# One PSUM bank instead of two for three of the four products of an expert block

### Which function is being tuned?

```python
probs = softmax(x @ router_w.T)
rw, sel = top_k(probs, 4)
rw = rw / sum(rw)
def body(acc, expert):
    gw, uw, dw, e = expert
    w_tok = sum(where(sel == e, rw, 0.0))
    h = silu(x @ gw.T) * (x @ uw.T)        # 256 -> 96 features
    y = h @ dw.T                           # 96 -> 256 features
    return acc + w_tok[:, None] * y
```

### Which lines change?

The transposed rows go to bank 0 for every block (before: 0 and 1 in turn), the transposed gated rows to bank 4 (before: 4 and 5), the expert outputs to bank 6 (before: 6 and 7). Gate and up keep banks 2 and 3. The three waits of TensorE ahead of these writes now ask for one eviction more each. Buffers in SBUF stay as they were.

```diff
@@ -1273,7 +1273,7 @@
                     if has(i, 0):
                         dve.wait_ge(xeT_done, i + 1)
                         wait(dve, gu_done, i - 1)
-                        dve.tensor_copy(xeT[:, q % 2, :, :].rearrange("p k t -> p (k t)"), bank[q % 2][:, 0:D])\
+                        dve.tensor_copy(xeT[:, q % 2, :, :].rearrange("p k t -> p (k t)"), bank[0][:, 0:D])\
                             .then_inc(xeT_evac, 1)
                         wait(dve, y_stored[k], 16 * uses(j, q))
                         dve.tensor_scalar(dest[:, k:k + 1], xe[:, k, D + 1:D + 2].bitcast(I32), skip_id[:, bass.ds(i, 1)],
@@ -1336,13 +1336,13 @@
                     if has(i, 2):
                         act.wait_ge(hhT_done, i - 1)
                         wait(act, ye_done, i - 3)
-                        act.activation(hhT[:, p2, :], bank[4 + p2][0:I, 0:P], ACT.Copy).then_inc(hhT_evac, 1)
+                        act.activation(hhT[:, p2, :], bank[4][0:I, 0:P], ACT.Copy).then_inc(hhT_evac, 1)
                     if has(i, 3):
 
                         k3 = (q - 3) % SLOTS
                         act.wait_ge(ye_done, i - 2)
                         act.wait_ge(dest_ready, i - 2)
-                        act.activation(ye[:, k3, :], bank[6 + p1][:, 0:D], ACT.Copy, scale=xe[:, k3, D:D + 1])\
+                        act.activation(ye[:, k3, :], bank[6][:, 0:D], ACT.Copy, scale=xe[:, k3, D:D + 1])\
                             .then_inc(ye_ready, 1)
 
                 def store(s, m):
@@ -1381,9 +1381,9 @@
                     p0, p1 = q % 2, (q - 1) % 2
                     if has(i, 0):
                         pe.wait_ge(xe_loaded[q % SLOTS], 16 * (uses(j, q) + 1))
-                        wait(pe, xeT_evac, i - 1)
+                        wait(pe, xeT_evac, i)
                         for kt in range(KT):
-                            ins = pe.transpose(bank[p0][:, kt * P:(kt + 1) * P],
+                            ins = pe.transpose(bank[0][:, kt * P:(kt + 1) * P],
                                                xe[:, q % SLOTS, kt * P:(kt + 1) * P], ident[:, :])
                         ins.then_inc(xeT_done, 1)
                     if q == 0 and not (isinstance(j, int) and j == 0):
@@ -1400,12 +1400,12 @@
                         known += experts_from(i)
                     if has(i, 2):
                         pe.wait_ge(hh_ready, i - 1)
-                        wait(pe, hhT_evac, i - 3)
-                        pe.transpose(bank[4 + p0][0:I, 0:P], hh[:, p0, :], ident[:, :]).then_inc(hhT_done, 1)
+                        wait(pe, hhT_evac, i - 2)
+                        pe.transpose(bank[4][0:I, 0:P], hh[:, p0, :], ident[:, :]).then_inc(hhT_done, 1)
                     if has(i, 3):
                         pe.wait_ge(hhT_evac, i - 2)
-                        wait(pe, ye_ready, i - 4)
-                        pe.matmul(bank[6 + p1][:, 0:D], hhT[:, p1, :],
+                        wait(pe, ye_ready, i - 3)
+                        pe.matmul(bank[6][:, 0:D], hhT[:, p1, :],
                                   dw_sb[:, bass.ds(known[q - 3 + FETCH], 1), :].rearrange("p a f -> p (a f)"),
                                   start=True, stop=True).then_inc(ye_done, 1)
 
```

### What did one profiled run look like?

How to read it: one execution, slowest core, us unless ns; L and a number is a source line. 1 busy time by engine, 2 the same in 40 slices (tenths; PEclk the granted TensorE clock), 3 DMA queues, 4 the chain that set the end, 5 groups by cost and what they waited for, 6 DMA issues and landing times. The chain is left out here.

```text
span 617.3 us, 12850 instructions
## 1 busy us (share of the span) xinstructions
PE 468.1 (76%) x2700; PEld 381.5 (62%) x2701; DVE 393.7 (64%) x1390; ACT 298.8 (48%) x951; POOL 330.9 (54%) x332
## 2 busy tenths in 40 slices
PE   4887998879987995730006899997989889898960
PEld 3455776757666674620005788986968778776850
DVE  4556689878978888739003545555756757575764
ACT  1264685738655776240002555664646454554540
POOL 2020207875777577777700646665646464655670
PEclk9998999989998997755556989999989897999995
DMA  7796301221212021389982746658777786857454
GB/s 233 244 251 157 104 1 62 79 92 47 84 63 95 35 94 68 100 292 287 166 163 84 246 144 187 185 176 281 206 259 242 239 251 213 274 179 250 129 179 170
DMA packets 60871, 102.04 MB, mean 165 GB/s; under 512 B 11036, under 2 KB 44969, under 8 KB 60130
## 3 DMA queue, kind: packets, MB, share of 16 engines
q1 hardware_dynamic: 41664, 63.49, 35.0%
q0 software_dynamic: 13888, 33.85, 16.7%
q10 hardware_dynamic: 5282, 4.33, 2.3%
HBM read 59.34 MB, written 46.48 MB: 171 GB/s over the span
## 5 line engine op out<-in xcount | busy, mean ns | idle before, releaser
L1258 POOL DMA_INDIRECT weighted_rows<-ye,dest x160 | 159.3, 996 | 133.6 <-ACT ye L1345 75.7
L479 POOL DMA_INDIRECT routed_rows<-rows,slot_u x128 | 132.8, 1038 | 42.9 <-issue 42.9
L1395 PE MATMUL bank<-gu_sb,xeT 128*128 x640 | 137.5, 339 | 2.6 <-DVE xeT L1276 1.6
L1386 PE MATMUL bank<-ident,xe 128*128 128x128 f32 x320 | 64.3, 283 | 63.6 <-DMA xe<-routed_rows 63.6
L1335 ACT ACTIVATE gate<-bank 128x96 f32<-128x96 f32 x160 | 40.0, 250 | 147.4 <-PE bank L1395 147.4
L1395 PEld LDWEIGHTS bank<-gu_sb,xeT 128*128 128x128 f32 x640 | 104.2, 197 | 7.0 <-issue 6.5
L1408 PE MATMUL bank<-mod_b,hhT 96*128 x320 | 99.6, 394 | 0.0
L1386 PEld LDWEIGHTS bank<-ident,xe 128*128 128x128 f32 x320 | 45.8, 147 | 84.3 <-issue 50.6
L1276 DVE COPY xeT<-bank 128x256 f32<-128x256 f32 x160 | 67.3, 420 | 32.7 <-PE bank L1386 32.5
L1345 ACT ACTIVATE ye<-bank,xe 128x256 f32<-128x256 f32 x160 | 75.7, 473 | 25.4 <-PE bank L1408 6.8
L1284 DVE TENSOR_TENSOR hh<-bank,gate 128x96 f32<-128x96 f32 x160 | 41.0, 256 | 52.7 <-ACT gate L1335 49.9
(11 more groups left out here) (172 smaller groups left out, 788.7 us busy)
## 6 DMA issues: line engine op xcount, KB each, us to landing
xe<-routed_rows SPq DMA_DIRECT2D x160, 129.0 KB
yk<-weighted_rows SPq DMA_DIRECT2D x16, 1024.0 KB, 6.7
gu_sb<-in_gu SPq DMA_DIRECT2D x4, 1536.0 KB, 8.3
routed_rows<-pad_rows SPq DMA_DIRECT2D x1, 4128.0 KB, 28.3
x_all<-in_x SPq DMA_DIRECT2D x8, 512.0 KB, 4.2
out<-res ACTq DMA_DIRECT2D x16, 256.0 KB, 2.2
mod_b<-in_dw SPq DMA_DIRECT2D x2, 1536.0 KB, 14.2
weighted_rows<-ye,dest POOLq DMA_INDIRECT x160
```

What stands on the lines that cost most here:

```text
L479: pool.indirect_dma_start(out=routed, out_offset=bass.IndirectOffsetOnAxis(ap=slot_u[:, par, u:u + 1], axis=0), in_=rows[:, par, c, k, :], ...
L1258: pool.indirect_dma_start(out=weighted, out_offset=bass.IndirectOffsetOnAxis(ap=dest[:, k:k + 1].bitcast(U32), axis=0), in_=ye[:, k, :], i ...
L1386: ins = pe.transpose(bank[p0][:, kt * P:(kt + 1) * P], xe[:, q % SLOTS, kt * P:(kt + 1) * P], ident[:, :])
L1395: ins = pe.matmul(bank[2 + p1][:, 0:2 * I], xeT[:, p1, kt, :], gu_sb[:, bass.ds(known[q - 1 + FETCH], 1), kt * 2 * I:(kt + 1) * 2 * I] .re ...
```

### What were the times without the change?

| What | us |
|---|---|
| device time, median of 3 runs | 615.35 (615.14 to 615.76) |
| the profiled execution's own time | 619.2 |
| its span in the profile | 617.3 |
| TensorE matmuls busy | 468.1 (76%) |
| VectorE busy | 393.7 (64%) |
| ScalarE busy | 298.8 (48%) |
| TensorE idle before the transposes of xe, waiting for xe | 63.6 |
| TensorE idle before gate and up, waiting for xeT | 1.6 |

### What was expected?

TensorE was taken to set the expert loop's pace, about 1.4 us per block, otherwise waiting for xe from DRAM. Seven 0.44 us delays, 3.1 us, counted half as 1.5 us, on 615.4 us gave 616.9 us, range 615.0 to 619.2.

### What happened to the run time?

Slower: a run takes 1.1% more time than it did.

The changed kernel took 620.62 us (median of 4 runs, 619.14 to 621.15) beside 615.25 us (median of 4 runs, 613.37 to 615.76). The quotient of these medians is 1.0087; the estimated ratio, which is not that quotient, is 1.011 of the time before, 95% interval 1.0065 to 1.0154. Executions of one kernel spread by about 2%: the ratios with their intervals leave out those more than 1.5% above the fastest of their kernel, and of the traces only the one with outputs back at two banks is of such a slow execution.

What follows compares the result with a forecast made beforehand.

Steps and rivals of the forecast that it cites:

- 0.31 us to spare: Expert loop, undisturbed stretch: the ye eviction ended at 382.45, the next write of that bank came at 382.76, 0.31 us later.
- the steady step should stay as it is: Expert loop with rows on hand: the three tighter TensorE waits were claimed to leave the block step at about 1.4 us.
- The forecast's own term: After seven yk waits, transposes start only behind the xeT copy: 0.44 us each, 3.1 us in all, half counted: 1.5 us.
- the 0.44 us of transposes: Transposes of the next block after a yk wait, at 480.74: claimed to delay gate and up by their 0.44 us.
- the wait of the gated rows: The hhT wait in the expert loop: claimed to ask only for the eviction the down matmul needs anyway; no cost counted.

### Why was the prediction wrong?

The forecast was 616.9 us, in 615.0 to 619.2; measured were 620.62 us. The direction was right, the size was not, and the largest cause that the runs show was one that the forecast had ruled out.

**Main cause: the output matmul waits for the eviction of the block just before, and this wait binds.** In the two undisturbed turns (blocks 16 to 48, where VectorE does not combine token rows yet) the step grew from 1.415 to 1.45 us, every fourth from 1.415 to about 1.6, the one across the end of a turn from 1.9 to 2.5: 1.65 us per turn of 16 blocks. With this one wait tightened in the kernel before and all banks left as they were, the two undisturbed turns took 49.30 us, against 46.27 before and 49.57 after the change, and the kernel took 1.0053 of its time (1.0017 to 1.0088), 3.2 us of the 4.9 to 5.4 us that the whole change cost. With the outputs alone given back their second bank, the two turns took 46.45 us. So the longer steps belong to this wait; that the rest of the lost time does is not shown. The bank is only what makes the wait necessary.

**The step that failed: "0.31 us to spare", so "the steady step should stay as it is".** The forecast took the wait of the output matmul to be met early. The time to spare was measured from the end of the eviction (382.45) to the start of the output matmul (382.76), as if the matmul could start the moment that its data were free. But the matmul's weights are loaded first, and that load had begun at 382.65: 0.20 us after the eviction. After the change the load starts 0.25 us after the eviction's end, step after step, and 0.25 us also in the last block, where no other block is left to work on, so about that much lies between the release and the load. 0.20 us is less than 0.25 us, and the wait binds. Measured to the matmul, the gap after the change is 0.31 and 0.32 us: of the forecast's 0.31 us nothing was to spare. Cutting the eviction in the changed kernel from 0.47 to 0.37 us, by leaving out half of its columns, brought the common step back to 1.41 us.

**What the forecast had no term for: the steps with other work in TensorE's queue.** With that shorter eviction the fourth steps stayed at 1.56 us and the turn ends at 2.5 us, and 2.0 of the 3.3 us remained. These are the steps in which the queue has other work between the instructions: reading expert ids, and at the end of a turn the loop's branch too. Before the change a step with a read was no longer than the others, a turn end about 0.5 us longer, and the reads took 333 ns at the median; with the tight wait steps with a read were 0.12 to 0.19 us longer than the others, turn ends 1.1 us, and the reads took 494 ns. The likely reason is that a wait that is met long ahead lets the queue do this work in advance, and one that is met at the last moment leaves it exposed. It fits all kernels that have the wait (fourth steps of 1.49 us and more, reads of 416 to 524 ns at the median, also where the wait alone was changed) and all that lack it (1.42 us and 332 to 334 ns in the undisturbed turns), but no run moved the reads elsewhere, so it is not shown. One read speaks against the read alone as the cause: in the first turn, which the program runs ahead of its loop, a read of 472 ns at 343.8 us lies in a step of the changed kernel that took 1.45 us like its neighbours (343.24 to 344.69). The Trainium skill says of TensorE that its queue is 64 deep and pulls weight loads ahead of matmuls under way (TensorE: Matmul & The Clock Gate, the table at its head). The trace agrees in part: before the change the weights of the output were loaded from 382.65 on, while the transpose of the gated rows ran on TensorE (382.65 to 382.92); no run here shows the depth.

**The forecast's own term, the transposes behind the waits for token rows (yk), was right in kind and too large.** The transposes of xe did come to wait for the xeT copy after each of these waits. But the 0.44 us of transposes, taken seven times and halved to 1.5 us, is a shown duration, not the delay: gate and up began 1.36 us after the combining resumed in place of 1.17, because they had stood 0.14 us behind the copy anyway, and now the transposes start 0.05 us behind it and delay gate and up by only another 0.28 us. And only six of the seven waits have a block behind them; the seventh came when the last gate and up was done. Six times 0.19 us is 1.1 us, near the 1.5 us by luck. With the transposed rows alone at one bank the kernel took 1.0000 of its time (0.9958 to 1.0043): no price was measured, and one of 0.2% is not excluded.

**Where the loss can be seen.** From the first output load to the end the loop took 3.7 us longer in the two traces, on a second chip 3.8 us. In the first pair the two undisturbed turns make 3.3 us of it, the first 12 steps 0.6 us (17.6 in place of 17.0), and the end of the loop behind block 144 another 0.7 us (41.92 in place of 41.25). Against that, blocks 12 to 16 took 8.5 us in place of 9.8, since the first long wait for loads happened to be shorter. In the six turns with combining, 1.65 us per turn would be 9.9 us, but blocks 48 to 144 took 167.91 us after and 167.47 before, on the second chip 168.13 and 166.03. The loop waits for loads there anyway, so the loss may go into these waits; that is not shown.

**What stays open.** The changed kernel lost 1.1% at first (0.65 to 1.54) and 0.8% on another chip (0.49 to 1.12), the tight output wait alone 0.53% (0.17 to 0.88), one bank for the outputs alone 0.42% (0.07 to 0.76). The rest may be noise, since the intervals overlap, or may come of the waits together. With the two transposes at one bank each the kernel took 1.0062 of its time (1.0016 to 1.0108), though its undisturbed steps were those of before, and with the transposed rows alone 1.0000. The medians of all runs put the former at 613.77 beside 611.84 us, only 0.3%. Whether the wait of the gated rows costs something outside the undisturbed turns wasn't settled: no run tightened that wait alone. Nor was it why the turns with combining were the shortest of all, 160 and 164 us, with the tight output wait alone; each is one trace.

### What carries over to other kernels?

Before a buffer is taken from a pipelined loop, measure the time to spare from the end of the reader to the first thing that the writer does, here a weight load, and ask of the trace how long a release takes to get there. A wait that is always met early may do more than cost nothing: here, once it was tight, the larger part of the loss appeared at the places where the queue reads its table or goes round its loop. Such a loss shows in the distance between equal instructions of consecutive steps; of the idle column it made 0.8 us.

### What did the runs show of the hardware?

- From the end of ScalarE's eviction of an expert output to the weight load that it released on TensorE there were 0.25 us in the undisturbed steps and in the last block, about half as long as the eviction itself (0.47 us).
- The read of expert ids in TensorE's queue, 333 ns at the median, took 494 ns and up to 631 ns in the changed kernel, and 416 ns with nothing but the output wait tightened.
- An eviction of half the columns (128 in place of 256) took 368 ns in place of 473, not half.
